# Moving two shared-expert tiles between the last routed blocks, and reordering the final merges of a decoder layer on one core

**Trace summary.** One profiled execution on the slowest core, in us unless ns is written; L12 is line 12 of the kernel. 1 busy time (PEld: TensorE's weight loads), 2 busy tenths in 40 slices (PEclk: granted clock), 3 DMA queues, 4 the chain that ended last, 5 costly groups with the idle time before them and its releaser, 6 DMA issues. The chain is left out here.

```text
span 676.0 us, 16086 instructions
## 1 busy us (share of the span) xinstructions
PE 628.5 (93%) x4486; PEld 578.0 (86%) x4486; DVE 481.9 (71%) x1492; ACT 402.2 (60%) x1249; POOL 418.2 (62%) x443
## 2 busy tenths in 40 slices
PE   3899999999999789999999899999999999999994
PEld 3788888888888577888887899899999999999993
DVE  3798899899898368999997665556666665666551
ACT  2677777777777345555553546566665666666551
POOL 6535644644553205777777755787777777777624
PEclk9899999999999779999999899999999999999998
DMA  3293232222222314555555379988888888888797
GB/s 120 66 323 121 81 104 67 88 83 88 74 74 82 82 57 143 186 186 187 186 179 162 135 157 161 197 142 136 134 138 138 137 139 135 137 136 137 107 207 106
DMA packets 76867, 89.87 MB, mean 133 GB/s; under 512 B 10888, under 2 KB 70920, under 8 KB 76296
## 3 DMA queue, kind: packets, MB, share of 16 engines
q0 software_dynamic: 25728, 34.42, 30.8%
q1 hardware_dynamic: 51080, 54.71, 27.7%
HBM read 45.62 MB, written 47.65 MB: 138 GB/s over the span
## 5 line engine op out<-in xcount | busy, mean ns | idle before, releaser
L762 POOL DMA_INDIRECT routed_sum<-scratch x75 | 116.7, 1555 | 35.9 <-ACT scratch L961 19.7
L713 POOL DMA_INDIRECT routed_rows<-scratch,slots x96 | 95.3, 993 | 30.1 <-issue 30.1
L1255 DVE SCALAR_TENSOR_TENSOR scratch<-scratch,bank 128x176 f32<-128x176 f32 x112 | 44.6, 398 | 86.5 <-ACT scratch L937 86.5
L937 ACT ACTIVATE scratch<-bank 128x176 f32<-128x176 f32 x144 | 45.8, 318 | 92.2 <-PE bank L1424 92.2
L1422 PE MATMUL bank<-wu_hi,xT_hi 128*128 (+1 forms) x288 | 94.4, 328 | 0.0
L1424 PE MATMUL bank<-wu_hi,xT_lo 128*128 (+1 forms) x288 | 93.4, 324 | 0.0
L1423 PE MATMUL bank<-wu_lo,xT_hi 128*128 (+1 forms) x288 | 93.1, 323 | 0.0
L836 ACT ACTIVATE scratch<-bank,nmax 128x128 f32<-128x128 f32 x256 | 71.9, 390 | 18.2 <-DVE nmax L1093 17.8
L762 POOL DMA_INDIRECT out_x<-scratch x37 | 57.5, 1554 | 16.4 <-DMA routed_sum<-scratch 6.9
L1503 PEld LDWEIGHTS bank<-scratch 128*128 128x128 f32 x512 | 63.7, 192 | 1.9 <-issue 1.2
L1607 PE MATMUL bank<-ident,scratch 128*128 128x128 f32 x448 | 59.8, 288 | 5.1 <-DVE scratch L1191 5.1
(11 more groups left out here) (198 smaller groups left out, 1727.4 us busy)
## 6 DMA issues: line engine op xcount, KB each, us to landing
scratch<-routed_rows SPq DMA_DIRECT2D x112, 136.5 KB, 2.7
scratch<-in_w_up SPq DMA_DIRECT2D x16, 396.0 KB, 3.2
scratch<-in_w_dn SPq DMA_DIRECT2D x16, 288.0 KB, 3.6
routed_sum<-pad_row SPq DMA_DIRECT2D x2, 2176.0 KB, 11.7
scratch<-in_x SPq DMA_DIRECT2D x32, 128.0 KB, 2.1
out_x<-routed_sum POOLq DMA_DIRECT2D x8, 512.0 KB, 9.7
scratch<-in_ctx_t SPq DMA_DIRECT2D x16, 192.0 KB, 2.7
routed_rows<-pad_row SPq DMA_DIRECT2D x17, 136.5 KB, 4.7
```

Of the source, the lines that this page charges most:

```text
L713: g.indirect_dma_start(xs, bass.IndirectOffsetOnAxis(ap=slots[:, t.r * 8 + k:t.r * 8 + k + 1], axis=0), rows[t.r], None).then_inc(x_scatte ...
L762: g.indirect_dma_start(targets[b % ARRAYS], bass.IndirectOffsetOnAxis(ap=ids, axis=0), y_out[u.x % Y_BUFS], None, compute_op=ALU.add).then ...
```

**Timings so far.**

- median of 3 runs: 676.67 us (675.49 to 677.33)
- the profiled execution: 677.72 us, span 676.0 us
- mean granted TensorE clock: 0.981
- PE busy: 628.5 us (93%)
- DVE, ACT, POOL busy: 71%, 60%, 62%
- DMA queue q0 (issued by GpSimd): 34.42 MB, 30.8% of 16 engines
- chain that ended last: PE 32%, DMA 8%

**Reference program.**

```python
topk_w, topk_ids = lax.top_k(scores, TOP_K)
combine = jnp.einsum('tk,tke->te', topk_w, jax.nn.one_hot(topk_ids, E, dtype=topk_w.dtype))
...
def body(acc, ew):
    w13_e, w2_e, c_e = ew
    y = _swiglu(x, w13_e, w2_e)
    return (acc + c_e[:, None] * y, None)
out, _ = lax.scan(body, jnp.zeros_like(x), (w13, w2, combine.T))
out = out + _swiglu(x, sw13, sw2)
...
x = x + _L0_ffn_ref(_layernorm(x, axis=-1), ...)
```

**Modification.** The late tiles 7 and 8 are moved ahead of the last two blocks (block 109, tile 7, block 110, tile 8, block 111). The last two blocks both add into the first extra sum. Meanwhile GpSimd issues the merges of the second extra sum (parts 1 and 2 after the add of block 110, parts 3 and 0 after that of block 111), then the joins of tiles 7 and 8, waits until these have landed, merges the first extra sum (parts 2, 3, 0, 1), and joins the other seven late tiles.

```diff
--- before.py
+++ after.py
@@ -59,6 +59,8 @@
 AHEAD = 12
 XS = NBLK + HS
 UNITS = NBLK + NS * HS
+SINGLE = 2
+THREE = NBLK - SINGLE
 
 
 class Tile:
@@ -405,8 +407,12 @@
         for t in range(EARLY):
             units += shared_units(NS * t, t, t)
         for b in range(NBLK):
-            units.append(Unit(NS * EARLY + b, EARLY + b, True, True, b - FULL if b >= FULL else None, None, b))
-        for t in range(EARLY, HS):
+            if b >= THREE:
+                t = EARLY + b - THREE
+                units += shared_units(len(units), b + t, t)
+            between = max(0, b - THREE + 1)
+            units.append(Unit(len(units), EARLY + b + between, True, True, b - FULL if b >= FULL else None, None, b))
+        for t in range(EARLY + SINGLE, HS):
             units += shared_units(NBLK + NS * t, NBLK + t, t)
         x_units = [u for u in units if u.begin]
 
@@ -418,6 +424,15 @@
             for s in range(UNITS + 2):
                 after = some(s + 2)
                 step(s, some(s), some(s - 1), some(s - 2), after if after and after.begin else None)
+
+        def sum_of(b):
+            return b % ARRAYS if b < THREE else 0
+
+        def added_to(a, b):
+
+            return len([n for n in range(b) if sum_of(n) == a])
+
+        block_units = [u for u in x_units if u.block is not None]
 
         def x_bank(u):
             return xb_b[0] if u.x < EARLY else xb_b[u.q]
@@ -567,11 +582,17 @@
                 if u.tile is not None:
                     sp.wait_ge(xb_turned, x + 1)
                 else:
-                    sp.wait_ge(y_added[u.block % ARRAYS], (u.block // ARRAYS + 1) * 16)
+                    sp.wait_ge(y_added[sum_of(u.block)], added_to(sum_of(u.block), u.block + 1) * 16)
+
+            def load_late(t, x):
+                held_until(x - AHEAD)
+                load_tile(t, x)
 
             def load_block(b, first):
 
-                x = EARLY + b
+                x = block_units[b].x
+                if b >= THREE:
+                    load_late(tile(EARLY + b - THREE), x - 1)
                 if x >= AHEAD:
                     held_until(x - AHEAD)
                 if b == FULL:
@@ -593,9 +614,8 @@
                 if b < E:
                     sp.wait_ge(ends_made, 1)
                     pad_rows(b)
-            for n in range(EARLY, HS):
-                held_until(NBLK + n - AHEAD)
-                load_tile(tile(n), NBLK + n)
+            for n in range(EARLY + SINGLE, HS):
+                load_late(tile(n), NBLK + n)
 
 
         @block.gpsimd
@@ -747,20 +767,22 @@
             for n in range(EARLY):
                 join_early(tile(n))
             pool.wait_ge(rows_cleared, 16 * ARRAYS)
-            for u in units:
-                if u.tile is not None:
-                    continue
-                b = u.block
+            def add_block(b):
+
+                u = block_units[b]
                 pool.wait_ge(y_taken, u.x + 1)
                 if b == ARRAYS - 1:
                     for i in range(2):
                         pool.wait_ge(out_stored[i], 16 * HS // 2)
                     for i in range(Y_BUFS):
                         pool.wait_ge(y_joined[i], 16 * len(range(i, EARLY, Y_BUFS)))
-                wait(pool, y_added[b % ARRAYS], b // ARRAYS * 16)
+                wait(pool, y_added[sum_of(b)], added_to(sum_of(b), b) * 16)
                 ids = x_blk[u.x % AHEAD][:, D + E:ROW].bitcast(U32)
-                g.indirect_dma_start(targets[b % ARRAYS], bass.IndirectOffsetOnAxis(ap=ids, axis=0),
-                                     y_out[u.x % Y_BUFS], None, compute_op=ALU.add).then_inc(y_added[b % ARRAYS], 16)
+                g.indirect_dma_start(targets[sum_of(b)], bass.IndirectOffsetOnAxis(ap=ids, axis=0),
+                                     y_out[u.x % Y_BUFS], None, compute_op=ALU.add).then_inc(y_added[sum_of(b)], 16)
+
+            for b in range(THREE):
+                add_block(b)
 
             def heads_of(a, part):
                 n = S // PARTS
@@ -770,20 +792,38 @@
                 g.dma_start(heads_of(out_rows[0:TOKENS, :], part), heads_of(accs[i][0:TOKENS, :], part), accum_op=ALU.add,
                             max_dma_last_dim=8192).then_inc(out_summed[part], 16)
 
-            pool.wait_ge(y_added[ARRAYS - 1], NBLK // ARRAYS * 16)
-            for i in range(ARRAYS - 1):
-                pool.wait_ge(y_added[i], len(range(i, NBLK, ARRAYS)) * 16)
-                for part in range(PARTS):
-                    wait(pool, out_summed[part], 16 * i)
-                    add_part(i, part)
-
-            def join_late(t):
-                pool.wait_ge(y_taken, NBLK + t.n + 1)
-                pool.wait_ge(out_summed[t.n * PARTS // HS], 16 * (ARRAYS - 1))
+            def join_late(t, merged):
+
+                pool.wait_ge(y_taken, t_x(t) + 1)
+                pool.wait_ge(out_summed[t.n * PARTS // HS], 16 * merged)
                 g.dma_start(out_heads[t.n], y_late[t.n - EARLY], accum_op=ALU.add).then_inc(y_late_joined, 16)
 
-            for n in range(EARLY, HS):
-                join_late(tile(n))
+            def t_x(t):
+                return [u.x for u in x_units if u.tile == t.n][0]
+
+            def second_array(part):
+                add_part(1, part)
+
+            def first_array(part):
+                pool.wait_ge(out_summed[part], 16)
+                add_part(0, part)
+
+            add_block(THREE)
+            for i in (1, 2):
+                pool.wait_ge(y_added[i], added_to(i, NBLK) * 16)
+            second_array(1)
+            second_array(2)
+            add_block(THREE + 1)
+            second_array(3)
+            second_array(0)
+            join_late(tile(7), 1)
+            join_late(tile(8), 1)
+            pool.wait_ge(y_late_joined, 16 * SINGLE)
+            pool.wait_ge(y_added[0], added_to(0, NBLK) * 16)
+            for part in (2, 3, 0, 1):
+                first_array(part)
+            for n in range(EARLY + SINGLE, HS):
+                join_late(tile(n), 2)
             for part in range(PARTS):
                 pool.wait_ge(out_summed[part], 16 * (ARRAYS - 1))
             pool.wait_ge(y_late_joined, 16 * LATE)
@@ -951,13 +991,15 @@
                     dst = y_late[u.tile - EARLY]
                 else:
                     dst = y_out[u.x % Y_BUFS]
-                    if u.x >= Y_BUFS:
-
-                        last = x_units[u.x - Y_BUFS]
+                    users = [w for w in x_units[0:u.x] if w.x % Y_BUFS == u.x % Y_BUFS
+                             and (w.tile is None or w.tile < EARLY)]
+                    if users:
+
+                        last = users[-1]
                         if last.tile is not None:
                             act.wait_ge(y_joined[last.x % Y_BUFS], (last.x // Y_BUFS + 1) * 16)
                         else:
-                            act.wait_ge(y_added[last.block % ARRAYS], (last.block // ARRAYS + 1) * 16)
+                            act.wait_ge(y_added[sum_of(last.block)], added_to(sum_of(last.block), last.block + 1) * 16)
                 a.copy(dst, yb_b[u.q][:, 0:D]).then_inc(y_taken, 1)
 
             def step(cur, x, sh, nx, nn):
```

**Estimate beforehand.** TensorE was taken to set the time to its last result at 667.1 us, and DMA engines the 8.9 us tail; a 0.9 us gain against 0 to 2 us lost gave +0.6 us, so 677.3 us, range 674.7 to 679.6.

**Outcome.** Run time stayed within half a per cent, up by 0.43%.

The changed kernel took 680.33 us (median of 9 runs, 678.72 to 681.42) against 677.19 us for the kernel before (9 runs). The ratio is 1.0043 (95% interval 1.0032 to 1.0055): 2.9 us slower. The profiled execution took 679.11 us with a span of 677.4 us.

The account below looks back on a forecast made before the run.

Parts of the forecast that it names:

- a merge started 0.9 us earlier: Second extra sum's first part: issued near 638.9 us instead of 639.8, as block 110's result comes near 636.9; gain 0.9 us.
- one add more among the merges: Block 111's add, its result near 642.5 us, falls among the merges and costs about 1.5 us of DMA time.
- the sum is +0.6 us: Whole kernel: nothing won on the path, 0 to 2 us lost; expected change +0.6 us, to 677.3 us.
- The results of the last two blocks: Blocks 110 and 111 before the final merges: results near 636.9 and 642.5 us.
- the 1.0 us estimated: Late-tile joins at the end: about 1.0 us of DMA work for each 128 KB join, at 132 GB/s.
- the wait for the two joins: Before the first sum's merges: its parts wait until tiles 7 and 8 land near 654 us, draining the queue about 2 us.
- 19.5 to 21 us: After tiles 7 and 8 land near 654 us: four parts end near 666.5, seven joins behind them at 673.5 to 675.
- the four parts of the first sum: Merges after the wait for tiles 7 and 8, which land near 654 us: the four parts end near 666.5 us.
- its own rows: Profile rows of the kernel before: four merged parts back to back take 10.1 us, 2.5 us each.
- The way to the other side: Final stage: DMA takes joins and parts side by side undrained, only the last join follows TensorE; 674.6 us (over 0.3% faster: 0.15).

**Why the prediction was wrong.**

An add puts a block's result into one of the three sums, a merge adds one 512 KB part of an extra sum to the output, and a join adds one late tile's result to it. The prediction said that the DMA engines, not TensorE, are the limit behind TensorE's last result; that a merge started 0.9 us earlier is more than paid for by a drained queue of about 2 us and by one add more among the merges; and that the sum is +0.6 us, so no change likelier than any other, at 677.3 us. The measured time is 680.33 us, ratio 1.0043 (1.0032 to 1.0055), above the range's 679.6 us.

**The main cause.** The DMA engines have the same work to do and stand idle longer. The new order of the units makes the last blocks' results late, and the new order of merges and joins gives back only a part of that. With tiles 7 and 8 between the last blocks, the last block's add starts 23.9 us ahead of TensorE's end instead of 31.7 us. With only this order changed, and merges and joins left as they were, the kernel took 684.67 us, 6.6 us more by the ratio (1.0098, 1.0065 to 1.0131). The rest of the change (the early merge of the second sum, the early joins, and the wait for them) gives back 3.7 us of that, and 2.9 us remain. In the last stage the DMA engines are busy 37.1 us with and without the change; they are idle 8.6 us instead of 5.2 us, and this difference of 3.4 us is nearly the 3.6 us by which the stretch from TensorE's end to the end of the span grew (8.9 to 12.5 us). In the changed kernel the idle time that is new lies in one place: from 14 to 8 us ahead of TensorE's end, where GpSimd may not merge the first sum until two joins have landed, they are idle 4.1 us, where before they had no idle time.

**What was right.** The results of the last two blocks came when the prediction said, 30.2 and 24.6 us ahead of TensorE's end. The direction of the sum was right. The first merge did start earlier, by 1.6 us rather than 0.9 us. A join is worth what was estimated: with two of them left out of the kernel before, it took 2.2 us less (ratio 0.9967, 0.9952 to 0.9983), 1.1 us a join, near the 1.0 us estimated. That this is the DMA engines' limit alone is not shown, as GpSimd, too, takes 0.98 us to issue a join.

**The step that failed** is the wait for the two joins: that they land near 654 us and drain the queue for about 2 us.

- In the changed kernel the DMA engines were busy 8% of the time from 652.5 to 657.0 us, where full work is 100%, which is 4.1 us idle in place of 2:

```profile
652.50:657.00 4.50, 4.50 (x36) 4.46 (x35) 2.65 (x11) 2.33 (x8) 1.22 (x3) 1.00 0.08 11
```

- The join that ended the wait took 9.21 us from issue to landing, since two merges of 512 KB were queued ahead of it, and those stood behind the last block's add in GpSimd's program. The wait ended 10.0 us ahead of TensorE's end (664.89 - 654.86), where the forecast had 13.1 us (667.1 - 654), and the first merge behind it was issued another 0.9 us later: 4.0 us late in all. The Trainium skill, "DMA: Bandwidth & Descriptors", in "Two DMAs through the same engine are not ordered", says that within one queue of one DMA engine descriptors start in order but are pipelined. The traces agree as far as the start goes: a block's add took 3.83 us to land in the kernel before and 7.30 us where two merges were queued ahead of it.

From that merge to the end of DMA, 9.7 us behind TensorE's end (37.1 + 8.6 - 36), it then took about 18.8 us (9.1 + 9.7), where the forecast had 19.5 to 21 us. So 0.7 to 2.2 us of the 4.0 us were made good by another error, and that was luck: the forecast let the four parts of the first sum run from 654 to 666.5 us, 12.5 us, while its own rows give 10.1 us for four parts and it names nothing for the rest. With 10.1 us its sum would have been a gain, further from the measured time. Its 1.5 us for one add among the merges stands on no row either, and no run measures it by itself.

**What the other arrangements show.** The idle time moves. With the first sum's parts 3 and 0 merged ahead of the wait, the DMA engines were busy 99% where they had been busy 32%, and the kernel took 680.12 us, the same as the changed one (ratio 1.0042, 1.0027 to 1.0057). The last joins, issued in the order of the tiles, now waited for a part merged third instead of first and started 1.9 us ahead of TensorE's end, and the busy time in the trace was 1.3 us higher (38.4 us). With the two tiles joined ahead of the second sum's last two merges, the engines were 100% busy from 14 to 8 us ahead of TensorE's end, but only 84% in the 12 us before that, as these merges stood behind joins that had to wait themselves; the kernel took 679.81 us (ratio 1.0034, 1.0015 to 1.0052). With the two moved tiles joined at the end, so that nothing waited for them early, the kernel took 681.12 us, and all nine joins waited for the part merged last. With the second sum's first two merges issued ahead of block 110's add, besides the edit of parts 3 and 0, the kernel took 682.26 us: that add landed late behind them, and block 111's add into the same sum waited for it.

**The way to the other side**, a time of 674.6 us if nothing drained, was not reached. Leaving the two joins out of the kernel before altogether gave 675.3 us, and none of the five arrangements of the moved tiles that were run came below 679.8 us. That does not close it: an earlier merge with joins in an order that fits the merges was not run.

What stays open: how much of the 2.9 us is the wait for the two joins. Each run that took this wait away, filled it or ended it sooner opened another (three times the last joins for a part merged late, once two merges of the second sum behind the early joins), so none prices it alone; parts merged in the order 3, 0, 2, 1 with the joins of tiles 12 and 13, which lie in part 3, ahead of those of tiles 9 to 11 would be the nearer test. Open is also why the busy time rose by 1.3 us where the independent merges and the joins run side by side, and which of the DMA engines and GpSimd sets the end. In the changed kernel GpSimd issued its last join 1.5 us later against TensorE's end than before, and from there to the end of the span it took 2.1 us more (8.33 against 6.26 us); with the parts 3 and 0 ahead of the wait it took 6.7 us again, with the last join another 0.8 us later. An order in which the last two blocks add into different sums with the early merge kept was not tried.

**What to carry to other kernels.**

When a stage is held by DMA work, compare orders by busy time and idle time of the DMA engines up to the end, at equal distance from the last compute, and not by one wait alone: here the busy time was the same with and without the change, and where a 4 us idle stretch was filled, the time stayed the same. When merges are put in another order, put what waits for them in an order that fits: three of the runs lost time to joins that waited for a part merged late. Before work is moved ahead of the last producers, ask which transfers wait for these producers, and price the delay by a run with the order alone; it cost 6.6 us here, for two joins that were worth 2.2 us in all. A short transfer that something waits for lands late behind long ones (7.3 us instead of 3.8 us for an add here), so ask what waits for it; joining the two tiles ahead of two of the merges ended the wait sooner, but its gain over the changed kernel can't be told from none.

**What the runs showed of the hardware that I had not expected.**

A block's add that lands in 3.8 us by itself took 7.3 us behind two merges of 512 KB, and a join of 128 KB, which landed in 4.1 us at the quickest, took 8.3 to 9.2 us behind two of them. And the engines do not end together: in the changed kernel, behind the second sum's last merge, the moved bytes fell from about 200 GB/s to under 50 and stayed there for some 2 us before the join landed:

```profile
DMA  7899987943222111000000000000000000009940
GB/s 117 130 205 153 246 118 112 218 71 42 35 35 35 29 29 12 12 12 12 1 0 0 0 0 0 0 0 0 0 0 0 0 0 0 0 0 515 140 47 0
```

These rows are the DMA view of the changed kernel from 651 to 658 us in 40 equal slices. The first is the mean busy share of the 16 engines in tenths: it falls in steps from 9 to 1, so some of them still work while the others stand idle.
